# A stack of local attention and feed-forward layers: straight residual, halved query projection, other orders on four engines

**Profile.** The page is one execution under the profiler, slowest core; times in us unless marked ns, Lnnn a source line. Parts: engine busy times, 40 slices in busy tenths (PEclk is TensorE's granted clock), DMA queues, the critical chain, the costliest instruction groups (busy, mean ns, idle before and its releaser), DMA issues. The chain is left out here.

```text
span 902.9 us, 18892 instructions; the slowest of 8 cores (892.8 to 902.9 us)
## 1 busy us (share of the span) xinstructions
PE 739.4 (82%) x7234; PEld 526.9 (58%) x7234; DVE 549.6 (61%) x1122; ACT 478.1 (53%) x832; POOL 268.1 (30%) x400
## 2 busy tenths in 40 slices
PE   3979975845999989998976948999899998849678
PEld 3866864633566656665655625666566566538447
DVE  5336322224788887887854446777778888635344
ACT  0533332223777777777752436777777767523432
POOL 5010001313444444444402044444444444200300
PEclk7989996967999999999996979999999999869989
DMA  6336001000225243352115301252525331112100
GB/s 165 99 80 193 2 1 42 2 1 11 64 57 165 56 152 96 111 158 51 42 48 161 113 0 43 51 169 61 163 61 164 88 119 43 48 53 88 52 1 7
DMA packets 34489, 69.56 MB, mean 77 GB/s; under 512 B 8152, under 2 KB 11488, under 8 KB 34400
## 3 DMA queue, kind: packets, MB, share of 16 engines
q1 hardware_dynamic: 34400, 68.35, 25.8%
HBM read 44.61 MB, written 0.13 MB: 50 GB/s over the span
## 5 line engine op out<-in xcount | busy, mean ns | idle before, releaser
L2630 POOL TENSOR_TENSOR stage_cos_k<-stage_raw_k,stack_tables 128x1024 f32<-128x1024 f32 x24 | 56.8, 2365 | 228.5 <-ACT stage_raw_k L2499 228.5
L2535 ACT ACTIVATE stack_kT<-stage_turn 64x512 f32<-64x512 f32 x96 | 56.5, 588 | 27.1 <-PE stage_turn L2349 25.9
L2390 PE MATMUL stage_context_psum<-stack_v_win,stage_probsT 128*32 128x128 f32 x1536 | 53.4, 281 | 20.7 <-ACT stage_probsT L2545 19.3
L2390 PEld LDWEIGHTS stage_context_psum<-stack_v_win,stage_probsT 128*32 128x32 f32 x1536 | 40.2, 111 | 43.9 <-ACT stage_probsT L2545 40.9
L2637 POOL TENSOR_TENSOR stage_sum_k<-stage_cos_k,stage_sin_k 128x1024 f32<-128x1024 f32 x24 | 56.8, 2365 | 1.9
L533 PE MATMUL stage_h_psum<-stage_xT,experts_w_up 128*128 128x256 f32 x192 | 54.1, 408 | 1.9 <-DMA experts_w_down<-in_L_w_down 1.4
L2313 PE MATMUL stage_kv_psum<-stack_wk,stage_z 128*128 128x512 f32 x96 | 51.1, 657 | 3.8 <-PEq L2213 3.8
L2545 ACT ACTIVATE stage_probsT<-stage_team_psum 128x512 f32<-128x512 f32 x48 | 28.3, 589 | 45.7 <-PE stage_team_psum L2376 45.7
L2367 PE MATMUL stage_team_psum<-stack_kT,stage_qT 128*32 128x128 f32 (+1 forms) x1536 | 51.9, 269 | 0.0
L2367 PEld LDWEIGHTS stage_team_psum<-stack_kT,stage_qT 128*32 128x32 f32 x1536 | 39.0, 109 | 22.0 <-issue 22.0
L2408 PE MATMUL stage_team_psum<-stage_ctxT,stack_wo 128*128 128x128 f32 x384 | 48.5, 279 | 0.0
(11 more groups left out here) (360 smaller groups left out, 1753.3 us busy)
## 6 DMA issues: line engine op xcount, KB each, us to landing
stack_v_win<-stage_v SPq DMA_DIRECT2D x144, 128.0 KB, 2.4
stack_wq<-in_T_wq SPq DMA_DIRECT2D x12, 512.0 KB, 6.6
stack_wk<-in_T_wk SPq DMA_DIRECT2D x12, 512.0 KB, 5.0
stack_wv<-in_T_wv SPq DMA_DIRECT2D x12, 512.0 KB, 7.9
stack_wo<-in_T_wo SPq DMA_DIRECT2D x12, 512.0 KB, 8.6
stack_v_win<-stage_v SPq DMA_DIRECT2D x72, 64.0 KB, 2.0
stack_w<-in_T_w SPq DMA_DIRECT2D x12, 341.0 KB, 7.1
stack_w<-in_T_w SPq DMA_DIRECT2D x12, 192.0 KB, 6.9
```

The source lines that it names most:

```text
L2390: ins = nc.tensor.matmul(tiles4(context_psum[:, :])[block_of(b), j, :], probsT[:, m, j, block_of(b)], v_win[:, half_of(step), b, :, GROUPE ...
L2535: nc.scalar.activation(kT[lane, pairs_of(m), h, here(step)], tiles4(turn[:, :])[lane], ACT.Copy).then_inc(att["kT"], 1)
L2630: nc.gpsimd.tensor_tensor(by_head(cos_k[:, :]), by_head(raw_k[:, :]), cos, ALU.mult).then_inc(att["turned_k"], 1)
```

**Timings so far.**

- time, median of 3: 907.84 us (905.34 to 927.16)
- profiled execution: 904.76 us, span 902.9 us on its slowest core
- busy over the span: TensorE 82%, VectorE 61%, ScalarE 53%, GpSimd 30%
- granted TensorE clock, mean: 0.928 on that core, 1.00 in 560 to 677 us
- in 606.8 to 630.2 us (23.4 us): TensorE 21.60, VectorE 17.99, ScalarE 17.20, GpSimd 9.24 us busy

**Reference program.**

```python
def shift_tokens(t):            # the upper half of the features comes from the token before
    a, s = jnp.split(t, 2, -1)
    s = jnp.pad(s, ((0, 0), (1, 0), (0, 0)))[:, :-1]
    return jnp.concatenate([a, s], -1)
...
def attn_layer(x, Wqkv, qs, ksc, Wo):    # 16 heads of 64, window 32
    q, k, v = jnp.split(x @ Wqkv, 3, -1)
    q = l2norm(q) * qs; k = l2norm(k) * ksc
    q = q * cos * scale + rotate_half(q) * sin * scale
    k = k * cos * inv + rotate_half(k) * sin * inv
    return local_attention(q, k, v) @ Wo
def ffn_layer(x, g, bln, W1, b1, W2, b2):
    a, gate = jnp.split(layernorm(x) @ W1 + b1, 2, -1)
    return a * gelu(gate) @ W2 + b2
for i in range(6):
    x = attn_layer(shift_tokens(x), ...) + x
    x = ffn_layer(shift_tokens(x), ...) + x
```

**Modification.** The residual is also kept unshifted, as `zs`; the adds that follow attention and feed-forward write one full tile each, GpSimd makes the shifted `z` from `zs` by two copies, and the turn to tokens takes the shift into two products with halves of the identity. The query projection is issued in two halves, with the first team's weighing and the second team's turn of probabilities between them. Keys are copied and scaled in halves. ScalarE copies `v` behind the gates and both copies of `qT`, where it stood ahead of the gates; VectorE's and GpSimd's lists are reordered.

```diff
 # TensorE
             def to_tokens(step):
...
-                pe.wait_ge(*att("zc", step, 2))
-                nc.tensor.transpose(fxs_psum, zc[:, layer_of(step) % 2, here(step)], chip.ident[:, :]).then_inc(att["fxs_psum"], 1)
+                pe.wait_ge(*att("zc", step, 1))
+                own, shifted_by_one = zc[:, layer_of(step) % 2, later(step)], zc[:, layer_of(step) % 2, here(step)]
+                nc.tensor.matmul(fxs_psum[:, low], own, chip.ident[:, low], start=True, stop=True)
+                nc.tensor.matmul(fxs_psum[:, high], shifted_by_one, chip.ident[:, high], start=True, stop=True).then_inc(att["fxs_psum"], 1)
...
                 e, u = s, s + 1
+                if runs(e):
+                    score(e, 0)
                 if runs(u):
                     project_k(u)
                 if runs(e):
                     score(e, 1)
                     turn_probs(e, 0)
                 if runs(u):
-                    project_q(u)
+                    project_q(u, 0)
                 if runs(e):
                     weigh(e, 0)
                     turn_probs(e, 1)
+                if runs(u):
+                    project_q(u, 1)
+                if runs(u) and not runs(e):
+                    project_v(u)
+                if runs(e):
                     weigh(e, 1)
...
-                if runs(u):
-                    score(u, 0)
 # ScalarE
                 if runs(u):
-                    copy_raw(u)
-                    squares(u, "k", raw_k[:, :], square_k)
+                    copy_raw(u, 0)
+                    copy_raw(u, 1)
                 if runs(e):
                     copy_probsT(e, 0)
                     exponential(e, 1)
+                if runs(u):
+                    squares(u, "k", raw_k[:, :], square_k)
+                if runs(e):
                     copy_probsT(e, 1)
...
                 if runs(u):
-                    copy_v(u)
+                    copy_kT(u, 1)
                 if runs(e):
                     gate(e)
                 if runs(u):
                     copy_qT(u, 0)
-                    copy_kT(u, 1)
                     copy_qT(u, 1)
-                if runs(e) and runs(u):
+                if runs(u) and runs(e):
+                    copy_v(u)
                     ready_exp()
...
-            straighten()
 # GpSimd
+            def shift_on(step):
+
+                pool.wait_ge(*att("zs", step, 1))
+                if half_of(step) == 0:
+                    pool.wait_ge(*att("proj", step + 1, PROJECTED["v"]))
+                nc.gpsimd.tensor_copy(z[low, here(step)], zs[low, here(step)]).then_inc(att["z"], 1)
+                nc.gpsimd.tensor_copy(z[high, later(step)], zs[high, here(step)]).then_inc(att["z"], 1)
+                pool.wait_ge(*att("z", step, 6))
...
                 if runs(u):
                     cos_of_k(u)
+                    sum_of_k(u)
                     clamp(u, "k")
-                    sum_of_k(u)
                     refine(u, "k")
                     clamp(u, "q")
-                    scale_k(u)
+                    scale_k(u, 0)
+                    scale_k(u, 1)
+                if runs(e):
+                    deviation(e)
+                if runs(u):
                     refine(u, "q")
                 if runs(e):
-                    deviation(e)
+                    shift_on(e)
 # VectorE
             def add_output(step):
...
-                nc.vector.tensor_tensor(to[low, here(step)], out_psum[low], z[low, here(step)], ALU.add).then_inc(att["zc"], 1)
-                nc.vector.tensor_tensor(to[high, later(step)], out_psum[high], z[high, later(step)], ALU.add).then_inc(att["zc"], 1)
+                if step >= HALVES:
+                    dve.wait_ge(*att("zs", step - 1))
+                nc.vector.tensor_tensor(zc[:, layer_of(step) % 2, later(step)], out_psum, zs[:, here(step)], ALU.add).then_inc(att["zc"], 1)
...
                 if runs(e):
+                    shift(e, 0)
                     sum_probs(e, 0)
                     shift(e, 1)
                 if runs(u):
                     by_sin(u, "k", kv_psum, sin_k)
+                if runs(e):
+                    sum_probs(e, 1)
+                    normal_context(e, 0)
+                if runs(u):
                     norms(u, "k", square_k)
                 if runs(e):
-                    normal_context(e, 0)
-                    sum_probs(e, 1)
                     normal_context(e, 1)
...
                 if runs(e):
                     add_output(e)
+                if runs(u):
+                    cos_of_q(u, 0)
+                if runs(e):
                     statistics(e)
                 if runs(u):
-                    cos_of_q(u)
+                    cos_of_q(u, 1)
                 if runs(e):
                     normalize(e)
...
-                if runs(u):
-                    shift(u, 0)
```

More of the change, by code:

```diff
@@ L2090 @@
 QK = 2
-NTH = dict(k=0, q=1, v=2)
-STACK_ENTRY = dict(norm_chain=1, moments=1, var=1, rstd=1, xn=1, tok=1)
-STACK_SIGNALS = dict(proj=3, raw_k=1, square=QK, norm2=QK, clamped=QK,
+NTH = dict(k=0, q=1)
+PROJECTED = dict(k=2, q=3, v=4)
+STACK_ENTRY = dict(norm_chain=1, moments=1, var=1, rstd=1, xn=1, tok=1, zs=1)
+STACK_SIGNALS = dict(proj=4, raw_k=2, square=QK, norm2=QK, clamped=QK,
                      logs=QK, root=QK, refining=3 * QK, rnorm=QK,
-                     by_sin=QK, turned_q=2, turned_k=2, rows_q=1, rows_k=1, qT_psum=TEAMS, qT=TEAMS, kT_psum=TEAMS, kT=2 * TEAMS,
+                     by_sin=QK, turned_q=3, turned_k=2, rows_q=1, rows_k=TEAMS, qT_psum=TEAMS, qT=TEAMS, kT_psum=TEAMS, kT=2 * TEAMS,
                      v=1, vwin=16 * 10, scores=TEAMS, negmax=TEAMS, shifted=TEAMS, probs=TEAMS, sums=TEAMS, rsum=TEAMS,
                      probsT_psum=TEAMS, probsT=TEAMS, pv=TEAMS, normal=TEAMS, ctxT_psum=TEAMS, ctxT=TEAMS,
-                     out_psum=1, zc=2, fxs_psum=1, norm_chain=1, moments=1, var=1, rstd=1, xn=1, fxnT_psum=1, fxnT=1,
-                     h_psum=2, gelu=FF_CHUNKS, hidden=FF_CHUNKS, f_psum=1, z=2, tok=1, leave=1, left=1)
+                     out_psum=1, zc=1, fxs_psum=1, norm_chain=1, moments=1, var=1, rstd=1, xn=1, fxnT_psum=1, fxnT=1,
+                     h_psum=2, gelu=FF_CHUNKS, hidden=FF_CHUNKS, f_psum=1, zs=1, z=2, tok=1, left=1)
 BUFFERS = 2
@@ L2165, in stage_stack @@
         ps = lambda name, shape: ctx.enter_context(nc.psum_tensor(chip.tag + name, shape, F32))
-        z = sb("z", [P, SEQ + 1])
+        z, zs = sb("z", [P, SEQ + 1]), sb("zs", [P, SEQ])
         weights, tables, ident_bf, band = chip.stack.weights, chip.stack.tables, chip.stack.ident_bf, chip.stack.band
@@ L2187, in stage_stack @@
         gelu, hidden = sb("gelu", [P, FF_CHUNKS, P]), sb("hidden", [P, FF_CHUNKS, P])
-        tokens, straight = sb("tokens", [P, HALVES, D]), sb("straight", [P, SEQ])
+        tokens = sb("tokens", [P, HALVES, D])
         q_psum, kv_psum, team_psum = ps("q_psum", [P, 2, 512]), ps("kv_psum", [P, 2, 512]), ps("team_psum", [P, TEAMS, 512])
@@ L2237, in _ @@
                     nc.scalar.activation(z[high, later(t)], turn[high, here(t)], ACT.Copy).then_inc(att["z"], 1)
+                nc.scalar.activation(zs[:, :], turn[:, 0:SEQ], ACT.Copy).then_inc(att["zs"], 1)
                 act.wait_ge(*att("z", HALVES))
+                act.wait_ge(*att("zs", 1))
             @block.vector
@@ L2300, in _ @@
                     for name in ("k", "q", "v"):
-                        load(after, "w" + name, "w" + name, *att("proj", step, NTH[name] + 1))
+                        load(after, "w" + name, "w" + name, *att("proj", step, PROJECTED[name]))
                     load(after, "wo", "wo", *att("out_psum", step, 1))
                     for name in ("w1", "w2", "cols"):
-                        load(after, name, "ffn", *att("z", step, 6))
+                        load(after, name, "ffn", *att("zs", step, 1))
             sp.wait_ge(*att("vwin", STEPS))
@@ L2308, in _, with project @@
         def _(pe):
[L2309 to L2314, removed]
+            def project(step, bank, n, c):
+                if c == 0:
+                    pe.wait_ge(*ready("w" + n, step))
+                ins = nc.tensor.matmul(bank[:, c, :], z[:, here(step)], weight("w" + n, step)[:, c * 512:(c + 1) * 512], start=True, stop=True)
+                if n == "k" or c:
+                    ins.then_inc(att["proj"], 1)
             def project_k(step):
@@ L2319, in project_k, with project_q @@
                 pe.wait_ge(*att("v", step))
[L2320 to L2325, removed]
+                project(step, kv_psum, "k", 0)
+                project(step, kv_psum, "k", 1)
+            def project_q(step, c):
+                if c == 0:
+                    pe.wait_ge(*att("qT", step))
+                project(step, q_psum, "q", c)
             def project_v(step):
-                pe.wait_ge(*att("raw_k", step, 1))
+                pe.wait_ge(*att("raw_k", step, 2))
                 pe.wait_ge(*att("by_sin", step, NTH["k"] + 1))
```

(71 more changed lines are left out.)

**Effect.** Run time went up by 8.2%.

The changed kernel takes 981.26 us (median of 4, 979.17 to 985.37), the kernel before on the same chip 908.59 us (median of 4, 905.34 to 927.16): a ratio of 1.082, with a 95% interval of 1.076 to 1.088. The forecast was 930 us, with a range that ended at 948. Ratios and the times of the experiments leave out executions in which one die was slower at a lower clock than the other.

The account below looks back on a forecast made before the run. The prediction took TensorE's in-order work, 24 steps of about 21.7 us, as the bound. Late windows add 10 times 0.8 and 12 times 1.9 us, 31 us; about 4 us return, shaded further down: 930 us, between 898 and 948.

Parts of the forecast that it names:

- The copy of v ends 0.7 us into the next step: ScalarE: v, copied behind both copies of qT, ends 3 us or more later, about 0.7 us into the next step.
- 8 or 10 transfers behind it complete the windows 6.9 or 8.1 us later: Window transfers behind v: issued serially in 5.02 or 6.29 us, the last landing 2.4 us after its issue.
- TensorE works in order and stands: First team's weighing: TensorE wants it at about 6.1 us; windows are there at 7.6 or 8.8 us.
- The rest of the change is worth 0.6 us a step: Work removed and added on TensorE, VectorE and GpSimd: step of some 21.1 us, about 13 us less over 22 steps.
- A shorter start and the dropped straightening give back 4 us: Outside the step estimates: a shorter start and no straightening return about 4 us of the 31 us added.
- The length of a step was read from one interval: Both stacks: steps of about 21.7 us, from the first team's scores at 630.15 and 651.87.
- The price of a stand was put at its length, less what is absorbed: Stand ahead of weighing: some absorbed later, steps of 22.5 and 23.6 us, 31 us more in all.
- the 5 us by which the sum was shaded down: Whole kernel: the summed time was lowered a little further because several of the ends overlap.

**Why the prediction was right in its cause and wrong in its size.**

The main cause of the loss is the copy of `v` on ScalarE, moved behind the gates and both copies of `qT`. The 8 or 10 transfers that follow it then complete the windows too late for the weighing, and TensorE waits. With the end of ScalarE's list put back in the changed kernel it took 892.6 and 894.7 us instead of 981.3; with the copy of `v` alone moved in the kernel before it took 1018.9 to 1023.5 us instead of 906.4. With the move kept but half of the transfers left out it took 896.9 to 900.3 us.

- **The copy of v ends 0.7 us into the next step.** The time was right: it ended 0.5 us in (659.91 against a first score at 659.39), where it had ended 2.8 us ahead of it. The way there was not worked out. In the kernel before, the second copy of qT ended at 631.03, a copy of v takes 1.01 us and the score began at 630.15, which gives 1.9 us, and with this move alone it was 1.8 us. What the other parts of the change take off, some 1.3 us, was not derived, so the agreement is in part luck.
- **8 or 10 transfers behind it complete the windows 6.9 or 8.1 us later.** Right as the shortest times, and too low in the mean: the weighing began 7.0 to 9.0 us behind v in steps with 8 transfers (7.6 on average) and 8.2 to 9.2 us in steps with 10 (8.5 on average).
- **TensorE works in order and stands.** Right: it stood ahead of the first weighing in 22 of 24 steps, for 1.9 to 4.1 us, and for 5.7 and 4.8 us in the last step of each stack, 68.5 us in all.
- **The rest of the change is worth 0.6 us a step.** Right: with v early, steps took 20.6 us on average against 21.2. What each of its parts gives (the halved query projection, the shorter work ahead of the normalizing, GpSimd's copies) was not measured.
- **A shorter start and the dropped straightening give back 4 us.** Not seen: with v early the kernel gained 12.7 us, and 22 steps of 0.6 us account for all of it.
- **The length of a step was read from one interval.** Wrong by 0.5 us: the 21.7 us between two scores is the longest step in that trace, the others take 21.2. The same interval gave the time at which TensorE wants to weigh, 6.1 us into the step, as one in which nothing waits; but its row shows a wait of 0.46 us. The changed kernel wanted to weigh 5.7 us into the step (668.10 less the stand of 3.05, against 659.39). So each stand was sized some 0.4 us too short.
- **The price of a stand was put at its length, less what is absorbed.** This is the step that failed: the clock had no term. The sum gave 0.8 and 1.9 us a step, 31 us in all, where steps grew by 3.35 us, some 74 us in 22 steps. A stand of 2.02 us was followed by 3.4 us at a granted clock of 0.50, and TensorE's busy time for the same step went from 19.5 to 21.1 us, after a stand of 4.1 us to 22.0 us. Over 20 steps it averages 20.94 us, against 19.46 us in the steps at 1.00: about 1.5 us a step, some 32 us, is TensorE at 1.2 GHz. The profile before shows a clock of 1.00 in the steps inside a stack, but in none of them did TensorE stand for more than 0.71 us.

What is left, 1.9 us a step or some 42 us, is the stand itself, 11 us more than the sum gave. Two readings give this estimate. On a core that kept its full clock, because the stands were filled with products whose results are not used, steps took 23.12 us against 21.22. And in the changed kernel, in each of the 40 steps (of 160 on eight cores) that kept 1.00, the step was 15.04 us longer than the time from v's end to the weighing; that time averages 8.04 us on the slowest core, which makes 23.1 us. The missing clock term, 32 us, the stand's 11 us, the 4 us not given back and the 5 us by which the sum was shaded down account for the 51 us between the growth that was forecast, 22 us, and the 73 us measured, to about a us.

That the clock has a part rests on a run too: with eight such products in each stand, the kernel had 30 us more TensorE work and took 960 and 969 us instead of 981, and the medians of the dies fell from 967 and 972 to 950 and 947 us.

The Trainium skill, "TensorE: Matmul & The Clock Gate", "Part 1: The HAM clock gate", states that the array falls from 2.4 to 1.2 GHz after it has been idle and comes back under sustained work. The trace agrees behind the stand of 2.02 us, with 0.50 between 691 and 694 us and 1.00 from 695 us on, though not every stand was followed by a fall.

**What to carry to other kernels.**

Before moving a copy back in a list, follow what is chained behind it to its last consumer and compare that with the slack in the trace: here 9.3 us lay between the copy's end and the weighing, the windows needed 6.9 to 9.4 of them in nearly all steps, and the move took 3.4. Check, too, that the row from which a slack is read did not wait itself. Where TensorE sets the time, price a new stand twice, by its length and by the half-speed work behind it; in this kernel the second was about three quarters of the first. And take the length of a step from many steps.

**What the runs showed of the hardware.**

The fall of the clock did not follow the length of the stand alone. A stand of 3.05 us (665.05 to 668.10) left the next stretch at 1.00, and one of 2.02 us, one step later, was followed by 0.50:

```profile
665.00:668.00 3.00, 0.06 (x1) 0.00 (x0) 2.08 (x5) 1.58 (x2) 2.66 (x2) 1.00 0.60 148
668.00:671.00 3.00, 2.90 (x54) 1.97 (x58) 1.76 (x2) 0.93 (x2) 0.77 (x1) 1.00 0.03 5
```

Over the eight cores, 40 of 160 steps kept 1.00 behind stands of 1.8 to 3.4 us, and in the other 120 the clock fell behind stands of 1.9 to 4.5 us. So the same kernel has steps of 22 to 27 us in a sequence that differs from core to core, and the time is that of the unluckiest of eight cores.

Two of the eight cores, both of one die, ran at 0.81 for some 150 us, about the first half of the first stack, while they were busy for over 95% of the time (57.5 and 58.7 of 60 us on core 6), in the kernel that filled the stands by their size. The Trainium skill, "TensorE: Matmul & The Clock Gate", "Why this matters for your kernels", names a 13/16 clock to expect when three or more cores of a die are busy, under a peak-current limiter; the 0.81 of core 6 is that number. But cores 4 and 5 of the same die kept 1.00 in the same stretch (260 to 380 us), where they were busy for 92 to 95% of the time, so the limiter as the cause is not shown. Nor are the idle products needed for a slow core 6: the kernel before, which has none in its steps, gave it a mean clock of 0.903 and 0.899 on that chip, where cores 0 to 5 had 0.929 or more. Whether the products made it worse was not tested.
